# Expert layer: end of the choice on GpSimd, the power on ScalarE, the other steps of the choice at other places

## What was changed

The last three steps of the choice (the weight of the second expert, the sum, the division) move from DVE to GpSimd, in two parts at leads 9 and 7. The power -0.5 of the variance leaves GpSimd; ScalarE does it as a logarithm and an exponential with scale -0.5, and GpSimd keeps variance and shift. The thirteen steps that DVE keeps stand at leads 17 to 9 instead of 17 to 4. Statistics and variances start two slots earlier. A new semaphore, gate_done, stands for the finished gates, and the number of own steps that GpSimd counts in a turn changes with its work. Setup loses one constant. `done` adds an increment of GpSimd's own semaphore to an instruction, and `settle` waits for it.

```diff
@@ -981,15 +981,19 @@
 AUX_JOBS = (("turn0", 35), ("turn1", 31), ("logits", 30))
 LEAD = dict(AUX_JOBS)
 LOGITS_LEADS = (30, 29, 28, 26)
-CHOOSE_LEADS = (17, 16, 14, 14, 13, 12, 10, 9, 9, 8, 6, 5, 4, 4)
+CHOOSE_LEADS = (17, 16, 16, 15, 14, 14, 13, 12, 12, 11, 10, 10, 9)
 CHOOSE_STEPS = len(CHOOSE_LEADS)
 GROUP = 2
 MANY = GROUP * TILES
-GAP_LEAD = 8
-STATS_LEAD, VARIANCES_LEAD, SCALES_LEAD, NORM_LEAD = 53, 45, 43, 40
+GAP_LEAD = 11
+
+GATE_LEADS = (9, 7)
+STATS_LEAD, VARIANCES_LEAD, RSTD_LEAD, SHIFTS_LEAD, NORM_LEAD = 55, 47, 45, 43, 40
+
+SCALE_STEPS = 7
 FIRST = -STATS_LEAD
 LOADS_AHEAD = 9
-MOE_STEPS_A_TURN = RING * (TILES + RSTD_STEPS)
+MOE_STEPS_A_TURN = RING * (TILES + SCALE_STEPS) + RING // GROUP * 2
 
 
 def batch_at(slot, lead):
...
@@ -1262,6 +1269,12 @@
                     act.wait_ge(aux_full[bank], before + 1)
                     return bank, ps_a[bank]
 
+                def scales(turn, b):
+                    act.wait_ge(var_ready, RING * turn + b + 1)
+                    act.activation(ln_var[:], stat_tmp[:, 1, :], ACT.Ln).then_inc(ln_ready, 1)
+                    act.wait_ge(ln_ready, RING * turn + b + 1)
+                    act.activation(t_scale[:, b % 2, 0, :], ln_var[:], ACT.Exp, scale=-0.5).then_inc(rstd_ready, 1)
+
                 def normalise(turn, b, t):
                     if t == 0:
                         act.wait_ge(scale_ready, RING * turn + b + 1)
@@ -1286,7 +1299,7 @@
                     p, before = pair(turn, slot)
                     wait(act, summed[p], before)
                     if slot % MANY == 0:
-                        act.wait_ge(gate_step, CHOOSE_STEPS * (RING // GROUP * turn + slot // MANY + 1))
+                        act.wait_ge(gate_done, RING // GROUP * turn + slot // MANY + 1)
                     for e in range(ON_DVE, E):
                         last = act.activation(scaled[:, p, slot % 2, e - ON_DVE, :],
                                               ps_y[y][1][:, (e - ON_DVE) * D:(e - ON_DVE + 1) * D], ACT.Copy,
@@ -1294,6 +1307,9 @@
                     last.then_inc(act_read[y], 1)
 
                 def jobs(turn, slot):
+                    b = batch_at(slot, RSTD_LEAD)
+                    if b is not None:
+                        scales(turn, b)
                     for t in range(TILES):
                         b = batch_at(slot, NORM_LEAD - t)
                         if b is not None:
@@ -1349,6 +1365,9 @@
                         ins = dve.tensor_reduce(top[:, 0, :], logits, AX.X, ALU.max)
                     else:
                         dve.wait_ge(gate_step, CHOOSE_STEPS * n + step)
+                    if step == 4:
+
+                        wait(dve, gate_done, n)
                     if step == 1:
                         ins = dve.tensor_tensor(equal[:], logits, wide(top[:, 0, :]), ALU.is_equal)
                     elif step == 2:
@@ -1370,16 +1389,12 @@
                     elif step == 9:
                         ins = dve.tensor_reduce(top_no[:, 1, :], equal[:], AX.X, ALU.min)
                     elif step == 10:
-                        dve.wait_ge(gap_exp, n + 1)
-                        dve.tensor_tensor(gap[:, 2, :], gap[:, 1, :], ones[:, 0:MANY], ALU.add)
                         ins = dve.tensor_tensor(chosen[:, 1, :, :], number[:], wide(top_no[:, 1, :]), ALU.is_equal)
                     elif step == 11:
-                        dve.reciprocal(gap[:, 3, :], gap[:, 2, :])
-                        ins = dve.tensor_tensor(chosen[:, 1, :, :], chosen[:, 1, :, :], wide(gap[:, 1, :]), ALU.mult)
+                        dve.wait_ge(gap_exp, n + 1)
+                        ins = dve.tensor_tensor(gap[:, 2, :], gap[:, 1, :], ones[:, 0:MANY], ALU.add)
                     elif step == 12:
-                        ins = dve.tensor_tensor(chosen[:, 1, :, :], chosen[:, 0, :, :], chosen[:, 1, :, :], ALU.add)
-                    elif step == 13:
-                        ins = dve.tensor_tensor(gate[:, b // GROUP % (RING // GROUP), :, :], chosen[:, 1, :, :], wide(gap[:, 3, :]), ALU.mult)
+                        ins = dve.reciprocal(gap[:, 3, :], gap[:, 2, :])
                     ins.then_inc(gate_step, 1)
 
                 def lower_half(turn, b, half):
...
@@ -1459,19 +1474,46 @@
                 def batch_variances(turn, b):
                     pool.wait_ge(counted, TILES * (RING * turn + b + 1))
                     wait(pool, scale_ready, RING * turn + b)
-                    variances(pool, done, settle, counts[:, b % 2, :, :], stat, D, EPS_TOKEN)
-
-                def batch_scales(turn, b):
-                    rstd(pool, done, settle, stat, t_scale[:, b % 2, 0, :], t_scale[:, b % 2, 1, :], minus_half[:],
-                         CONSTANT).then_inc(scale_ready, 1)
+                    variances(pool, done, settle, counts[:, b % 2, :, :], stat, D, EPS_TOKEN).then_inc(var_ready, 1)
+
+                def batch_shifts(turn, b):
+                    total, _, spread = stat
+                    pool.wait_ge(rstd_ready, RING * turn + b + 1)
+                    done(pool.tensor_tensor(spread, total, t_scale[:, b % 2, 0, :], ALU.mult))
+                    settle(True)
+                    pool.tensor_scalar(t_scale[:, b % 2, 1, :], spread, -0.5, CONSTANT, ALU.mult, ALU.add
+                                       ).then_inc(scale_ready, 1)
+
+                def gates(turn, b, part):
+
+                    n = RING // GROUP * turn + b // GROUP
+                    def wide(a):
+                        return a.unsqueeze(2).broadcast_to([TILE, MANY, E])
+
+                    second = chosen[:, 1, :, :]
+                    if part == 0:
+                        pool.wait_ge(gate_step, CHOOSE_STEPS * n + 11)
+                        pool.wait_ge(gap_exp, n + 1)
+                        done(pool.tensor_tensor(second, second, wide(gap[:, 1, :]), ALU.mult))
+                    else:
+                        settle()
+                        done(pool.tensor_tensor(second, chosen[:, 0, :, :], second, ALU.add))
+                        settle()
+                        pool.wait_ge(gate_step, CHOOSE_STEPS * (n + 1))
+                        pool.tensor_tensor(gate[:, b // GROUP % (RING // GROUP), :, :], second, wide(gap[:, 3, :]), ALU.mult
+                                           ).then_inc(gate_done, 1)
 
                 def scales(turn, slot):
+                    for part, lead in enumerate(GATE_LEADS):
+                        b = batch_at(slot, lead)
+                        if b is not None and b % GROUP == 0:
+                            gates(turn, b, part)
                     b = batch_at(slot, VARIANCES_LEAD)
                     if b is not None:
                         batch_variances(turn, b)
-                    b = batch_at(slot, SCALES_LEAD)
+                    b = batch_at(slot, SHIFTS_LEAD)
                     if b is not None:
-                        batch_scales(turn, b)
+                        batch_shifts(turn, b)
 
                 def steps_so_far():
                     return count[0] + MOE_STEPS_A_TURN * count[1]
```

More of the change, by code:

```diff
@@ L137, in variances @@
     settle(True)
-    done(pool.tensor_scalar(diff, diff, 0.25, eps, ALU.mult, ALU.add))
+    return pool.tensor_scalar(diff, diff, 0.25, eps, ALU.mult, ALU.add)
 def rstd(pool, done, settle, tmp, scale_out, shift_out, minus_half, more=0.0):
@@ L861, in normalise_rows @@
                     t = [row_tmp[:, i, :] for i in range(5)]
-                    variances(pool, done, settle, row_stats[:, par, :, :], t[0:3], W, EPS_ROW)
+                    done(variances(pool, done, settle, row_stats[:, par, :, :], t[0:3], W, EPS_ROW))
                     rstd(pool, done, settle, t[0:3], t[3], t[4], minus_half[:]).then_inc(row_ready, 1)
@@ L875, in pixel_scales @@
                     t = [pix_tmp[:, i, :] for i in range(3)]
-                    variances(pool, done, settle, pix_stats[:, par, :, :], t, C, EPS_PIX)
+                    done(variances(pool, done, settle, pix_stats[:, par, :, :], t, C, EPS_PIX))
                     rstd(pool, done, settle, t, pix_scale[:, par, 0, :], pix_scale[:, par, 1, :],
@@ L1051, in experts @@
         number = sb("number", [TILE, MANY, E])
-        minus_half = sb("minus_half2", [TILE, TILES])
+        ln_var = sb("ln_var", [TILE, TILES])
         counts = sb("counts", [TILE, 2, TILES, 6])
@@ L1083, in _ @@
                 pool.memset(ident[:], 0.0).then_inc(set_const, 1)
-                pool.memset(minus_half[:], -0.5).then_inc(set_const, 1)
                 pool.memset(ones[:], 1.0).then_inc(set_const, 1)
-                pool.wait_ge(set_const, 3)
+                pool.wait_ge(set_const, 2)
                 pool.affine_select(out=ident[:], in_=ident[:], compare_op=ALU.not_equal, fill=1.0, base=0,
@@ L1094, in _ @@
             def _(pe):
-                pe.wait_ge(set_const, 3)
+                pe.wait_ge(set_const, 2)
                 pe.wait_ge(set_in, 16 * 4)
@@ L1104, in _ @@
                 dve.wait_ge(set_in, 16 * 4)
```

(10 more changed lines are left out.)

## What the kernel has to compute

```python
t = _to_tokens(x)                                  # 98,304 tokens of 128 numbers
t = t + _L0_ffn_ref(_ln_t(t), router_w, router_b, expert_w, expert_b)

def _ln_t(v, eps=1e-5):
    m = jnp.mean(v, axis=-1, keepdims=True)
    s = jnp.var(v, axis=-1, keepdims=True)
    return (v - m) / jnp.sqrt(s + eps)

def _L0_ffn_ref(x, router_w, router_b, expert_w, expert_b):
    router_probs = jax.nn.softmax(x @ router_w + router_b, axis=-1)
    top_p, top_i = jax.lax.top_k(router_probs, 2)
    top_p = top_p / jnp.sum(top_p, axis=-1, keepdims=True)
    expert_out = jnp.einsum('bnd,edc->bnec', x, expert_w) + expert_b
    gathered = jnp.take_along_axis(expert_out, top_i[..., None], axis=2)
    return jnp.einsum('bnk,bnkc->bnc', top_p, gathered)
```

## Baseline

| | |
|---|---|
| time, median of 3 runs | 5196.22 us (5193.24 to 5198.47) |
| the profiled execution: time, span | 5195.2 us, 5193.4 us |
| PE, DVE, ACT, POOL busy over the whole span | 93%, 76%, 73%, 66% |
| granted TensorE clock, mean | 0.988 |
| expert layer, 4000 to 4500 us: PE, DVE, ACT, POOL busy | 467.4, 475.2, 400.4, 451.7 us |

### Profiler output for the unedited kernel

The page is one execution under the profiler, slowest core; times in us unless marked ns, Lnnn a source line. Parts: engine busy times, 40 slices in busy tenths (PEclk is TensorE's granted clock), DMA queues, the critical chain, the costliest instruction groups (busy, mean ns, idle before and its releaser), DMA issues. The chain is left out here.

```text
span 5193.4 us, 136697 instructions
## 1 busy us (share of the span) xinstructions
PE 4847.4 (93%) x38519; PEld 3622.6 (70%) x38519; DVE 3936.1 (76%) x9088; ACT 3769.2 (73%) x8417; POOL 3416.4 (66%) x6649
## 2 busy tenths in 40 slices
PE   4999999999999999999999999996999999999998
PEld 3677677777677777777777777674777777777776
DVE  4666667766667667676677666675899999999999
ACT  2777777777777777777777677775778788777887
POOL 5455555555555555564565555554899989989998
PEclk9999999999999999999999999998999999999999
DMA  2666676666676676666666666666112112112112
GB/s 75 159 167 160 155 171 157 162 168 153 160 168 160 163 169 162 161 159 161 163 158 163 164 157 157 167 161 177 50 67 68 67 67 72 67 67 69 66 67 68
DMA packets 343448, 681.83 MB, mean 131 GB/s; under 512 B 70188, under 2 KB 109352, under 8 KB 342632
## 3 DMA queue, kind: packets, MB, share of 16 engines
q1 hardware_dynamic: 334832, 670.38, 50.9%
q10 hardware_dynamic: 7800, 2.01, 0.2%
HBM read 174.66 MB, written 108.53 MB: 55 GB/s over the span
## 5 line engine op out<-in xcount | busy, mean ns | idle before, releaser
L684 DVE TENSOR_REDUCE neg_max<-ps_s 128x4 f32<-128x1024 f32 x975 | 1189.6, 1220 | 550.2 <-PE ps_s L385 542.8
L530 ACT ACTIVATE prob<-ps_t 128x1024 f32<-128x1024 f32 x972 | 995.1, 1024 | 491.3 <-PE ps_t L401 485.4
L422 PE MATMUL ps_o<-prob,v_sb 128*32 128x256 f32 x7776 | 1027.9, 385 | 15.9 <-ACT prob L530 15.8
L1291 ACT ACTIVATE scaled<-ps_y,gate 128x128 f32<-128x128 f32 x3072 | 887.0, 388 | 114.6 <-PE ps_y L1233 101.5
L1408 DVE SCALAR_TENSOR_TENSOR part<-ps_y,gate,part 128x128 f32<-128x128 f32 x2304 | 790.1, 343 | 35.7
L401 PE MATMUL ps_t<-st 97*128 97x256 f32 x3888 | 664.5, 293 | 42.7 <-DMA st<-max_rows 42.5
L385 PE MATMUL ps_s<-st 96*128 96x256 f32 x3900 | 663.8, 293 | 30.0 <-DVE neg_max L684 21.1
L422 PE MATMUL ps_r<-prob,ones 128*32 128x256 f32 x5184 | 685.3, 385 | 0.0
L401 PEld LDWEIGHTS ps_t<-st 97*128 97x128 f32 x3888 | 546.1, 190 | 177.5 <-DMA st<-max_rows 82.6
L666 DVE SCALAR_TENSOR_TENSOR nat<-ps_w,qk_bias,nat 128x512 fp32r<-128x512 f32 x492 | 366.6, 745 | 371.3 <-ACT nat L569 371.3
L1233 PE MATMUL ps_y<-e_hi,t_hi 128*128 128x512 f32 x1536 | 555.3, 443 | 90.0 <-DVE part L1408 61.6
(11 more groups left out here) (174 smaller groups left out, 11544.0 us busy)
## 6 DMA issues: line engine op xcount, KB each, us to landing
st<-nat SPq DMA_DIRECT2D x1312, 192.0 KB, 4.0
st<-nat SPq DMA_DIRECT2D x1312, 96.0 KB, 3.3
t_in<-mixed SPq DMA_DIRECT2D x105, 512.0 KB, 3.7
out_dram<-t_out SPq DMA_DIRECT2D x192, 256.0 KB, 2.2
y<-in_x_dram SPq DMA_DIRECT2D x152, 256.0 KB, 2.8
acc<-in_x_dram SPq DMA_DIRECT2D x148, 256.0 KB, 3.1
mixed<-acc SPq DMA_DIRECT2D x111, 256.0 KB, 2.6
mixed<-acc SPq DMA_DIRECT2D x185, 128.0 KB, 2.4
```

Source lines behind the costliest of these rows:

```text
L422: mm = pe.matmul(bank[first:first + HD, cols], left, prob[:, h, half * SEQ:(half + 1) * SEQ], start=(half == 0), stop=(half == 1), tile_po ...
L530: act.activation(prob[:, 2 * pair:2 * pair + 2, :].rearrange("p h s -> p (h s)"), ps_t[:], ACT.Exp, scale=SCALE).then_inc(exp_done, 1)
L684: dve.tensor_reduce(neg_max[:, k % 2, 4 * pair:4 * pair + 4], ps_s[:].rearrange("p (a t) -> p a t", a=4), AX.X, ALU.max, negate=True).then ...
L1291: last = act.activation(scaled[:, p, slot % 2, e - ON_DVE, :], ps_y[y][1][:, (e - ON_DVE) * D:(e - ON_DVE + 1) * D], ACT.Copy, scale=gate[ ...
```

## Measured

About level: a run takes 0.22% less time than it did.

The changed kernel takes 5182.0 us (median of 10 runs, 5173.2 to 5189.5) against 5194.0 us before (10 runs, 5181.2 to 5199.7). The ratio is 0.9978, with an interval of 0.9969 to 0.9988: 12 us faster, between 6 and 16 us. The prediction had 34 us.

A forecast was written before the change was run, and what follows sets the result against it. DVE was taken to bound the expert layer, GpSimd nearly. From 31.9 us a period, 30.4 after the moves, stretching and crowding left 31.2: 0.7 us less over 48 periods, 34 us, so 5,162 us, range 5,125 to 5,195.

The forecast's parts named there:

- What bounds the layer: Expert layer: DVE, busy 475 of 500 us, bounds it; GpSimd nearly does, and TensorE stands 6.5% behind.
- What leaves DVE: On DVE, three operations of 0.67, 0.79 and 0.28 us go; with overlapping tails, counted as 1.5 us a period.
- What GpSimd and ScalarE gain and lose: GpSimd swaps two 1.65 us powers for three 0.45 us operations, relieved by 1.7 us; ScalarE gains under 1 us.
- The steps that stay on DVE: DVE operations of two SBUF inputs, stretched more beside GpSimd's wide steps, cost some 0.5 us a period.
- The crowding: Thirteen steps in nine of sixteen slots put DVE about 2 us behind TensorE; three result banks absorb most.
- TensorE's floor: TensorE's own work, 93.5% of the 31.9 us period, keeps the period from falling below 29.8 us.

## Afterwards

### Why the prediction was wrong in size

The kernel got faster by 12 us (5194.0 to 5182.0), where the prediction had 34 us in the expert layer, 0.7 us in each of 48 periods of 16 slots. The main cause: the operations of the choice that stay on DVE were lengthened where they meet GpSimd's wide additions, by 1.44 us a period, which is nearly all of the 1.52 us that left DVE. 1.07 us of this came with the closer leads: with the same change at the old leads the kernel took 5116.6 us. Point by point:

**What bounds the layer: right.** The prediction said that DVE bounds it, with GpSimd close and TensorE 6.5% behind. (The 6.5% are TensorE's own idle share; behind DVE, 467 against 475 us busy of 500, it was less than 2%.) After the change DVE is busy 477 of 500 us, as before, TensorE fell from 467 to 454 us and GpSimd from 452 to 419. DVE is the only engine without room.

**What leaves DVE: right.** The prediction counted 1.5 us a period for the three steps that move. From start to start they took 1.52 us before.

**What GpSimd and ScalarE gain and lose: right, with one effect left out.** The three steps take 0.46, 0.46 and 0.41 us on GpSimd, estimated at 0.45; its busy time fell by 2.2 us a period, for 1.7 predicted. ScalarE's wait of 140 us for the scales went, and its wait for TensorE's products rose from 77 to 142 us. Neither engine sets the pace. But DVE had waited a little for ScalarE, for the first part of the turned tile (6.8 us of idle time in 1,150). That wait is gone in every kernel with the power on ScalarE and stands in both with the power on GpSimd; counted from start to start it is worth 0.3 us a period. The prediction had no such term.

**The steps that stay on DVE: the right mechanism, mis-sized threefold.** This is the term that failed. The prediction took 0.5 us a period off the gain because more of the steps left would be stretched beside wide operations of GpSimd. It was 1.44 us: the thirteen steps kept cost DVE 3.94 us a period before and 5.38 after, so of the 1.52 us freed 0.08 were left. With GpSimd's two additions cut to 4 of 128 numbers the same steps cost 2.50 us, each 128x128 step took 0.28 us, and the kernel took 5056.5 us: GpSimd's wide work is what stretches them.

The prediction blamed the power that leaves GpSimd and the wide steps that come in its place. The power moved alone did lengthen the steps, from 5.46 to 6.07 us, but 0.50 us of that in the three that the change takes away from DVE. The three steps new on GpSimd stretched none: the one step of DVE that starts beside one of them takes 0.16 us. With the whole change but the steps at their old leads, where they meet what the prediction reasoned about, the thirteen cost 4.31 us, 0.37 more than before, near the 0.5. What the term lacked is the other part of the change, the closer leads, which the prediction priced only as crowding. At the old leads the kernel took 5116.6 us (0.9848 of before, 0.9831 to 0.9864), and the period was 30.35 us instead of 31.76. So the moves by themselves are worth 75 us, and the new placement (of DVE's steps and, with them, of GpSimd's three) takes 65 us of them back. 1.07 us of its 1.41 us a period are meetings of steps that read two SBUF inputs with GpSimd's wide operations. The other 0.32 are in the weightings. Most of it, 2 x 0.13 us, is that two more steps stand behind a slot's last weighting, where a step costs 0.20 us, instead of between two dependent ones, where it costs 0.07.

**The crowding: right that the banks absorb it.** The prediction feared that thirteen steps in nine slots outrun three result banks, and thought that the banks would absorb most of it. Its sum leaves 0.3 us a period for this (30.4 and 0.5 are 30.9, and it expected 31.2), with no working. No wait for a bank showed: DVE waited 3.1 us of 1,150 for TensorE after the change, and with GpSimd's additions cut to 4 numbers the same crowded steps ran at 28.89 us a period.

**TensorE's floor: wrong, without effect here.** The prediction took TensorE's busy share times the period, 29.8 us, as a floor. With those narrow additions the same TensorE work was busy 97.1% of 28.89 us, 28.1 us, at a granted clock of 1.00 in both: its busy share times the period is no floor.

**In sum by parts**, with periods in us: the power on ScalarE alone raised 31.88 to 32.23 (5202.3 us, ratio 1.0016, which makes 8 us where the periods make 17, as they come from the slowest of its runs); the three steps to GpSimd brought 32.23 to 30.35; the closer leads took 30.35 to 31.76. The closer leads alone on the kernel before changed nothing (0.9990, 0.9977 to 1.0003), as they relieved the last three steps, from 1.52 to 0.56 us, while stretching the others, from 3.94 to 4.44, and the weightings, from 19.97 to 20.35. The parts don't add up; each depends on what GpSimd does beside them. Open is how to tell ahead which placement is a good one: the changed kernel with all steps one slot later took 5171.0 us, with all one weighting earlier in their slots 5200.8, at the old leads 5116.6. That the price is a meeting with the additions is shown by the run with narrow ones; that the closer leads are the part that brings it about holds for these places, and not for every closer placement. And whether the power's move is worth anything once the three steps are gone was not tried.

### What to carry to other kernels

When work moves off the engine that bounds, price again every two-input operation that stays, beside what the other engine will do then: its duration is a property of the meeting, not of the operation, and here the mean of one step ranged from 0.28 to 1.21 us between kernels. A change that moves work and places the rest anew should be timed in both parts; here one part brought 75 us and the other cost 65. In a chain of dependent operations, put independent ones in the gaps, one to a gap.

### What the runs showed of the hardware that was not expected

- The two engines block whole instructions, in the order in which they start. A DVE step of two SBUF inputs that starts behind a GpSimd addition ends 0.15 us after it (4518.35 and 4518.20 us); one that starts together with it takes 0.28 us and lengthens the addition from 1.31 to 1.43 us. Over the seven kernels with wide additions, 4000 to 5090 us, 696 steps of two 128x128 inputs started 0.06 to 0.5 us into an addition, and all ended 0.14 to 0.16 us after it; 49 started within 0.02 us of its start, and none took longer than 0.28 us. DVE's reductions (0.27 to 0.28 us) and the weightings from PSUM (0.34 us) kept one duration in all kernels.
- Even an operation of 16 columns pays in full: the step that adds one to the gap's exponential took 0.16 us after the change and 0.83 with the steps one weighting earlier. Such a step ended 0.03 us after the addition that it met.
- A dependent DVE operation started 0.38 us after the one in front, an independent one 0.26 us after it, both lasting 0.34 to 0.35 us: to depend on the result in front, through a semaphore of the own engine, cost 0.12 us here. One independent operation in between hides it: the next weighting starts 0.44 us after the last for 0.37 without it. A second one costs 0.2 us. The Trainium skill, "VectorE: DVE Perf Modes", section "The DRAIN you can't avoid", reports for eight chained copies that a semaphore after each costs nothing extra. In this trace a dependent operation with its wait does cost extra, 0.38 for 0.26 us, and the measurement decides for this kernel; no run here took the semaphore from a dependent operation, so which part of the 0.12 us is the semaphore's is not shown.
